# Cross-attention and a folded feed-forward on eight cores: new orders of the loads and of the steps of every engine

## The diff under test

The lists are replaced by others; the code that runs the steps is the same. No matmul, transpose or load is added or taken away. Of ScalarE's steps, nine conversions of weights to the high half go to VectorE (w0.1, w0.3, w1.3, w2.0, wk.2, wk.3, wo.0, wo.1, wq.1) and four come from it (w1.0, w2.1, wq.0, wv.1); six copies of transposed probabilities go from ScalarE to VectorE (copy.0.2, 0.7, 1.5, 2.4, 2.5, 3.0) and four the other way (1.4, 3.1, 3.3, 3.7). Low halves are exchanged between VectorE and GpSimd (w2.0 and w1.0, ctx, wq.2, wo.0, wo.2 to VectorE; w0.3, w1.3, w2.1, w2.2, w2.3, wo.3, wq.1, wv.2 to GpSimd). The normalisations xnorm.3.0, xnorm.3.1, ynorm.1.1, ynorm.2.0 and ynorm.2.1 go from VectorE to GpSimd; ynorm.3.0 and res2.2.1 come from it.

```diff
--- before.py
+++ after.py
@@ -60,61 +60,61 @@
 
 
 LOADS = """
-w0.0 w1.0 w1.1 wk.3 w0.1 x0 w1.2 w0.2 wk.0 w0.3 w1.3 ctx w2.1 wk.1 w2.3 wk.2 w2.2 w2.0 x1 bk wq.0 wq.3 wq.2 wq.1
-wo.3 wo.0 wv.3 wv.0 x2 wo.2 wv.2 bo bv bq wv.1 bf wo.1 x3
+w0.0 w1.0 w0.1 w1.1 x0 w0.2 w1.2 w0.3 w2.2 w1.3 wk.0 wk.1 ctx wk.3 w2.3 wk.2 w2.1 w2.0 bq wq.2 x1 wq.0 bk wv.1 wq.1
+wo.3 wq.3 bo wo.2 bv x2 wv.0 wv.2 wo.0 bf x3 wo.1 wv.3
 """
 ORDER = {
     "tensor": """
-        WH.0.0 W.0.0 HOLD.0.0 HOLD.0.1 WH.0.1 W.0.1 HOLD.0.2 WH.0.2 W.0.2 WH.0.3 W.0.3 XT.0.0 XT.0.1 K.0.0 K.0.1
-        K.0.2 K.0.3 W.1.0 W.1.1 W.1.2 W.1.3 KT.0.0 Q.0.0 Q.0.1 XT.1.0 Q.0.2 Q.0.3 XT.1.1 S.0.0 Q.1.0 Q.1.1 Q.1.2
-        Q.1.3 XT.2.0 XT.2.1 S.0.1 V.0.0 T.0.0 T.0.1 Q.2.0 Q.2.1 T.0.2 S.1.0 T.0.3 T.0.4 T.0.5 T.0.6 Q.2.2 Q.2.3
-        T.0.7 X.0.0 S.1.1 X.0.1 XT.3.0 O.0.0 O.0.1 XT.3.1 S.2.0 Z.0.0 T.1.4 T.1.5 F.0.0 T.1.6 T.1.7 Q.3.0 Q.3.1
-        Q.3.2 X.1.0 X.1.1 S.2.1 Q.3.3 O.1.0 O.1.1 T.2.4 Z.0.1 S.3.0 Z.1.0 F.0.1 F.1.0 T.2.5 T.2.6 T.2.7 T.3.0 X.2.0
-        X.2.1 S.3.1 T.3.1 O.2.0 Z.1.1 O.2.1 F.1.1 T.3.2 T.3.3 T.3.4 T.3.5 T.3.6 T.3.7 X.3.0 X.3.1 Z.2.0 O.3.0 O.3.1
-        Z.2.1 F.2.0 Z.3.0 F.2.1 Z.3.1 F.3.0 F.3.1 F.3.2
-""",
+        HOLD.0.0 WH.0.0 HOLD.0.1 W.0.0 WH.0.1 HOLD.0.2 W.0.1 WH.0.2 W.0.2 WH.0.3 W.0.3 K.0.0 K.0.1 XT.0.0 XT.0.1 K.0.2
+        K.0.3 W.1.0 W.1.1 W.1.2 W.1.3 Q.0.0 Q.0.1 XT.1.0 KT.0.0 Q.0.2 XT.1.1 Q.0.3 S.0.0 Q.1.0 Q.1.1 XT.2.0 Q.1.2 Q.1.3
+        XT.2.1 S.0.1 V.0.0 T.0.0 T.0.1 Q.2.0 T.0.2 Q.2.1 S.1.0 T.0.3 T.0.4 T.0.5 T.0.6 Q.2.2 Q.2.3 T.0.7 X.0.0 S.1.1
+        X.0.1 XT.3.0 XT.3.1 O.0.0 O.0.1 S.2.0 T.1.4 Z.0.0 Q.3.0 T.1.5 F.0.0 T.1.6 T.1.7 Q.3.1 X.1.0 X.1.1 S.2.1 O.1.0
+        O.1.1 Z.0.1 T.2.4 Q.3.2 S.3.0 Z.1.0 T.2.5 F.0.1 Q.3.3 T.2.6 T.2.7 F.1.0 X.2.0 X.2.1 S.3.1 T.3.0 T.3.1 O.2.0
+        Z.1.1 O.2.1 T.3.2 T.3.3 T.3.4 T.3.5 F.1.1 T.3.6 T.3.7 X.3.0 X.3.1 Z.2.0 O.3.0 O.3.1 Z.2.1 F.2.0 Z.3.0 F.2.1
+        Z.3.1 F.3.0 F.3.1 F.3.2
+    """,
     "scalar": """
-        hi.wk.3 hi.w0.1 hi.w1.2 hi.wk.0 hi.w0.3 hi.w1.3 hi.ctx.0 hi.wk.1 hi.w2.3 hi.wk.2 fhi.0.0 fhi.0.1 hi.w2.0
-        fhi.0.2 fhi.0.3 fhi.1.0 xhi.0.0 xhi.0.1 fhi.1.1 hi.wq.1 hi.wq.3 hi.wo.0 fhi.1.2 fhi.1.3 qhi.0.0 qhi.0.1
-        khi.0.0 hi.wo.2 qhi.0.2 xhi.1.0 xhi.1.1 qhi.0.3 exp.0.0 exp.0.1 qhi.1.0 qhi.1.1 exp.0.2 exp.0.3 qhi.1.2
-        qhi.1.3 xhi.2.0 xhi.2.1 hi.wo.1 exp.0.4 exp.0.5 exp.0.6 exp.0.7 copy.0.1 qhi.2.0 qhi.2.1 copy.0.2 exp.1.0
-        exp.1.1 exp.1.2 exp.1.3 copy.0.7 qhi.2.2 qhi.2.3 chi.0.0 chi.0.1 exp.1.4 exp.1.5 exp.1.6 exp.1.7 xhi.3.0
-        xhi.3.1 zhi.0.0 copy.1.5 exp.2.0 exp.2.1 exp.2.2 exp.2.3 qhi.3.0 qhi.3.1 qhi.3.2 tanh.0.0 chi.1.0 chi.1.1
-        exp.2.4 exp.2.5 qhi.3.3 exp.2.6 exp.2.7 zhi.0.1 zhi.1.0 copy.2.4 exp.3.0 exp.3.1 exp.3.2 copy.2.5 tanh.0.1
-        exp.3.3 chi.2.0 chi.2.1 copy.3.0 tanh.1.0 exp.3.4 exp.3.5 zhi.1.1 exp.3.6 exp.3.7 copy.3.2 tanh.1.1 copy.3.4
-        copy.3.5 copy.3.6 chi.3.0 chi.3.1 zhi.2.0 zhi.2.1 zhi.3.0 tanh.2.0 tanh.2.1 zhi.3.1 tanh.3.0 tanh.3.1
-        tanh.3.2
-""",
+        hi.w1.0 hi.w1.2 hi.wk.0 hi.wk.1 hi.ctx.0 fhi.0.0 hi.w2.3 fhi.0.1 hi.w2.1 fhi.0.2 fhi.0.3 fhi.1.0 xhi.0.0
+        hi.wv.1 hi.wq.0 fhi.1.1 xhi.0.1 hi.wq.3 fhi.1.2 qhi.0.0 fhi.1.3 qhi.0.1 khi.0.0 qhi.0.2 xhi.1.0 hi.wo.2 xhi.1.1
+        qhi.0.3 exp.0.0 qhi.1.0 exp.0.1 exp.0.2 qhi.1.1 exp.0.3 xhi.2.0 qhi.1.2 qhi.1.3 xhi.2.1 exp.0.4 exp.0.5 exp.0.6
+        exp.0.7 qhi.2.0 qhi.2.1 copy.0.1 exp.1.0 exp.1.1 exp.1.2 exp.1.3 qhi.2.2 qhi.2.3 chi.0.0 chi.0.1 exp.1.4
+        exp.1.5 exp.1.6 exp.1.7 xhi.3.0 xhi.3.1 copy.1.4 zhi.0.0 qhi.3.0 exp.2.0 exp.2.1 exp.2.2 exp.2.3 tanh.0.0
+        qhi.3.1 chi.1.0 chi.1.1 exp.2.4 exp.2.5 exp.2.6 exp.2.7 zhi.0.1 zhi.1.0 qhi.3.2 exp.3.0 exp.3.1 qhi.3.3
+        tanh.0.1 exp.3.2 exp.3.3 tanh.1.0 chi.2.0 chi.2.1 exp.3.4 copy.3.1 exp.3.5 exp.3.6 zhi.1.1 exp.3.7 copy.3.2
+        copy.3.4 copy.3.5 copy.3.3 copy.3.6 copy.3.7 tanh.1.1 chi.3.0 chi.3.1 zhi.2.0 zhi.2.1 tanh.2.0 zhi.3.0 zhi.3.1
+        tanh.2.1 tanh.3.0 tanh.3.1 tanh.3.2
+    """,
     "vector": """
-        hi.w0.0 hi.w1.0 hi.w1.1 lo.wk.3 xstat.0.0 hi.w0.2 lo.w1.2 lo.w0.2 xnorm.0.0 lo.wk.0 lo.w0.3 lo.w1.3 hi.w2.1
-        xnorm.0.1 lo.w2.1 lo.wk.1 lo.w2.3 hi.w2.2 lo.wk.2 lo.w2.2 flo.0.0 flo.0.1 flo.0.2 flo.0.3 xstat.1.0 hi.wq.2
-        flo.1.0 kbias.0.0 xnorm.1.1 xnorm.1.0 hi.wq.0 lo.wq.1 lo.wq.3 lo.wq.0 xlo.0.0 xlo.0.1 xstat.2.0 hi.wv.3
-        hi.wv.0 flo.1.1 hi.wv.2 flo.1.2 flo.1.3 klo.0.0 qlo.0.0 qlo.0.1 qlo.0.2 xnorm.2.0 xlo.1.0 xlo.1.1 max.0.0
-        max.0.1 max.0.2 max.0.3 qlo.0.3 lo.wv.2 xnorm.2.1 qlo.1.0 qlo.1.1 hi.wo.3 hi.wv.1 rec.0.0 xstat.3.0 lo.wo.3
-        rec.0.1 rec.0.2 qlo.1.2 qlo.1.3 max.0.4 max.0.5 xlo.2.0 max.0.6 xlo.2.1 max.0.7 rec.0.3 rec.0.4 rec.0.5
-        vals.0.0 copy.0.0 xnorm.3.0 rec.0.6 rec.0.7 qlo.2.0 qlo.2.1 max.1.0 max.1.1 copy.0.3 copy.0.4 rec.1.0
-        max.1.2 max.1.3 rec.1.1 copy.0.5 copy.0.6 rec.1.2 tp.1.0 tp.1.1 rec.1.3 tp.1.2 qlo.2.2 qlo.2.3 tp.1.3
-        max.1.4 max.1.5 clo.0.0 clo.0.1 max.1.6 max.1.7 xnorm.3.1 res.0.0 ystat.0.0 ynorm.0.0 rec.1.4 rec.1.5
-        rec.1.6 rec.1.7 xlo.3.0 xlo.3.1 res.0.1 zlo.0.0 copy.1.4 max.2.0 max.2.1 max.2.2 max.2.3 arg.0.0 rec.2.0
-        rec.2.1 ystat.0.1 copy.1.6 copy.1.7 rec.2.2 tp.2.0 rec.2.3 qlo.3.0 qlo.3.1 qlo.3.2 res2.0.0 tp.2.1 tp.2.2
-        tp.2.3 clo.1.0 max.2.4 max.2.5 clo.1.1 rec.2.4 max.2.6 max.2.7 res.1.0 ystat.1.0 ynorm.0.1 qlo.3.3 ynorm.1.0
-        res.1.1 rec.2.5 rec.2.6 max.3.0 max.3.1 rec.2.7 zlo.0.1 zlo.1.0 max.3.2 max.3.3 rec.3.0 ystat.1.1 rec.3.1
-        arg.0.1 arg.1.0 copy.2.6 copy.2.7 rec.3.2 rec.3.3 clo.2.0 clo.2.1 max.3.4 ynorm.1.1 max.3.5 max.3.6 max.3.7
-        rec.3.4 rec.3.5 copy.3.1 zlo.1.1 res.2.0 rec.3.6 rec.3.7 res.2.1 ystat.2.0 ystat.2.1 arg.1.1 copy.3.3
-        res2.1.1 copy.3.7 ynorm.2.0 clo.3.0 ynorm.2.1 clo.3.1 res.3.0 ystat.3.0 zlo.2.0 zlo.2.1 res.3.1 ystat.3.1
-        zlo.3.0 ynorm.3.1 arg.2.0 arg.2.1 res2.2.0 zlo.3.1 arg.3.0 arg.3.1 arg.3.2 res2.3.1 res2.3.2
-""",
+        hi.w0.0 lo.w1.0 hi.w0.1 hi.w1.1 xstat.0.0 hi.w0.2 lo.w0.2 lo.w1.2 hi.w0.3 hi.w2.2 hi.w1.3 xnorm.0.1 lo.wk.0
+        xnorm.0.0 lo.wk.1 lo.ctx.0 hi.wk.3 lo.wk.3 flo.0.0 hi.wk.2 lo.wk.2 hi.w2.0 lo.w2.0 flo.0.1 flo.0.2 flo.0.3
+        hi.wq.2 xstat.1.0 hi.wq.1 flo.1.0 xlo.0.0 hi.wo.3 lo.wq.2 lo.wq.0 xnorm.1.0 lo.wq.3 xlo.0.1 xnorm.1.1 flo.1.1
+        kbias.0.0 flo.1.2 xstat.2.0 qlo.0.0 qlo.0.1 flo.1.3 klo.0.0 hi.wv.2 hi.wv.0 qlo.0.2 xlo.1.0 hi.wo.0 max.0.0
+        xlo.1.1 max.0.1 hi.wv.3 qlo.0.3 rec.0.0 xnorm.2.0 max.0.2 xnorm.2.1 qlo.1.0 max.0.3 rec.0.1 qlo.1.1 xstat.3.0
+        xlo.2.0 rec.0.2 rec.0.3 max.0.4 max.0.5 qlo.1.2 qlo.1.3 max.0.6 xlo.2.1 max.0.7 rec.0.4 vals.0.0 rec.0.5
+        copy.0.0 lo.wo.0 hi.wo.1 copy.0.2 qlo.2.0 rec.0.6 rec.0.7 qlo.2.1 max.1.0 copy.0.3 max.1.1 copy.0.4 max.1.2
+        max.1.3 rec.1.0 copy.0.5 copy.0.6 rec.1.1 lo.wo.2 rec.1.2 tp.1.0 tp.1.1 qlo.2.2 copy.0.7 clo.0.0 qlo.2.3
+        max.1.4 max.1.5 rec.1.3 tp.1.2 clo.0.1 max.1.6 max.1.7 tp.1.3 res.0.0 rec.1.4 ystat.0.0 rec.1.5 ynorm.0.0
+        xlo.3.0 rec.1.6 xlo.3.1 res.0.1 ystat.0.1 max.2.0 rec.1.7 max.2.1 qlo.3.0 zlo.0.0 max.2.2 copy.1.5 rec.2.0
+        arg.0.0 rec.2.1 max.2.3 copy.1.6 rec.2.2 copy.1.7 ynorm.0.1 tp.2.0 qlo.3.1 clo.1.0 rec.2.3 clo.1.1 res2.0.0
+        max.2.4 tp.2.1 max.2.5 max.2.6 tp.2.2 tp.2.3 rec.2.4 max.2.7 res.1.0 ystat.1.0 rec.2.5 rec.2.6 copy.2.4 res.1.1
+        ynorm.1.0 zlo.0.1 max.3.0 max.3.1 zlo.1.0 rec.2.7 qlo.3.2 ystat.1.1 rec.3.0 arg.0.1 copy.2.5 rec.3.1 max.3.2
+        max.3.3 qlo.3.3 rec.3.2 copy.2.7 copy.2.6 arg.1.0 clo.2.0 rec.3.3 max.3.4 clo.2.1 max.3.5 copy.3.0 rec.3.4
+        max.3.6 max.3.7 rec.3.5 res.2.0 rec.3.6 zlo.1.1 res.2.1 ystat.2.0 rec.3.7 arg.1.1 res2.1.1 clo.3.0 clo.3.1
+        ystat.2.1 res.3.0 zlo.2.0 ystat.3.0 res.3.1 ynorm.3.0 ystat.3.1 arg.2.0 zlo.2.1 ynorm.3.1 zlo.3.0 res2.2.0
+        arg.2.1 res2.2.1 zlo.3.1 arg.3.0 arg.3.1 arg.3.2 res2.3.1 res2.3.2
+    """,
     "gpsimd": """
-        lo.w0.0 lo.w1.0 lo.w1.1 lo.w0.1 xrstd.0.0 lo.ctx.0 lo.w2.0 lo.wq.2 xrstd.1.0 lo.wv.3 xrstd.2.0 lo.wo.0
-        bias.0.0 bias.0.1 bias.1.0 lo.wo.2 lo.wv.0 lo.wv.1 xrstd.3.0 norm.0.0 norm.0.1 norm.0.2 lo.wo.1 bias.1.1
-        norm.0.3 norm.0.4 norm.0.5 norm.0.6 norm.0.7 norm.1.0 norm.1.1 norm.1.2 norm.1.3 yrstd.0.0 norm.1.4 norm.1.5
-        norm.1.6 norm.1.7 norm.2.0 norm.2.1 norm.2.2 norm.2.3 norm.2.4 yrstd.0.1 yrstd.1.0 norm.2.5 norm.2.6
-        norm.2.7 norm.3.0 norm.3.1 yrstd.1.1 res2.0.1 norm.3.2 norm.3.3 bias.2.0 bias.2.1 bias.3.0 norm.3.4 norm.3.5
-        res2.1.0 norm.3.6 norm.3.7 bias.3.1 yrstd.2.0 yrstd.2.1 yrstd.3.0 ynorm.3.0 yrstd.3.1 res2.2.1 res2.3.0
-""",
+        lo.w0.0 lo.w0.1 lo.w1.1 xrstd.0.0 lo.w0.3 lo.w1.3 lo.w2.2 lo.w2.3 lo.w2.1 lo.wq.1 xrstd.1.0 lo.wv.1 lo.wv.2
+        bias.0.0 lo.wv.0 xrstd.2.0 lo.wv.3 bias.0.1 lo.wo.3 norm.0.0 bias.1.0 norm.0.1 bias.1.1 xrstd.3.0 norm.0.2
+        norm.0.3 norm.0.4 norm.0.5 norm.0.6 xnorm.3.0 lo.wo.1 norm.0.7 norm.1.0 norm.1.1 norm.1.2 xnorm.3.1 norm.1.3
```

(7 more changed lines are left out.)

## The program it belongs to

```python
def _layernorm(x, axis=-1, eps=1e-05):
    m = jnp.mean(x, axis=axis, keepdims=True)
    v = jnp.var(x, axis=axis, keepdims=True)
    return (x - m) / jnp.sqrt(v + eps)
# x: (4, 2048, 512) f32; ctx_1024: (4, 128, 512) f32; 16 heads of 32; all weights 512 wide
def _L0_xattn_ref(q, k, v, in_proj_weight, in_proj_bias, out_w, out_b):
    qp = q @ w_q.T + b_q
    kp = k @ w_k.T + b_k
    vp = v @ w_v.T + b_v
    ...
    attn = jnp.einsum('bhtd,bhsd->bhts', qh, kh) * scale
    attn = jax.nn.softmax(attn, axis=-1)
    ctx = jnp.einsum('bhts,bhsd->bhtd', attn, vh)
    ...
    return ctx @ out_w.T + out_b
def _L0_ffn_ref(x, weight, aux_weight1, aux_weight2, bias):
    h = jnp.einsum('btc,cd->btd', x, weight)
    h = jnp.einsum('btc,cd->btd', h, aux_weight1)
    h = jnp.einsum('btc,cd->btd', h, aux_weight2)
    return jnp.tanh(h + bias)
x = x + _L0_xattn_ref(_layernorm(x, axis=-1), ctx_1024, ctx_1024, ...)
x = x + _L0_ffn_ref(_layernorm(x, axis=-1), ...)
```

## The kernel as it stood

| | before |
|---|---|
| median of 3 executions | 151.1 us (150.84 to 153.1) |
| profiled execution, span of the slowest core | 149.0 us (cores 147.9 to 149.0) |
| mean granted TensorE clock, die 0 and die 1 | 0.993 and 0.996 |
| PE busy | 141.7 us, 95% |
| PEld busy | 119.9 us, 80% |
| DVE busy | 117.9 us, 79% |
| ACT busy | 90.7 us, 61% |
| POOL busy | 75.4 us, 51% |

### One profiled run, no edit

One profiled execution on the slowest core, in us unless ns is written; L12 is line 12 of the kernel. 1 busy time (PEld: TensorE's weight loads), 2 busy tenths in 40 slices (PEclk: granted clock), 3 DMA queues, 4 the chain that ended last, 5 costly groups with the idle time before them and its releaser, 6 DMA issues.

```text
span 149.0 us, 3445 instructions; the slowest of 8 cores (147.9 to 149.0 us)
## 1 busy us (share of the span) xinstructions
PE 141.7 (95%) x1222; PEld 119.9 (80%) x1222; DVE 117.9 (79%) x247; ACT 90.7 (61%) x342; POOL 75.4 (51%) x77
## 2 busy tenths in 40 slices
PE   7999999999999899999999999999999999999960
PEld 7977776889999889877888979888878895888860
DVE  1549799799999998999979889889668796467550
ACT  3034580652569999797965993959888856011430
POOL 1762311504992899772066550446699990071330
PEclk9999999999999999999999999999999999999996
DMA  5999999999100000002947005836020012000214
GB/s 143 179 331 307 292 346 352 308 290 298 45 4 2 4 0 0 7 0 49 202 98 218 7 2 142 185 69 244 0 75 0 3 68 75 0 0 0 75 70 141
DMA packets 8224, 17.26 MB, mean 116 GB/s; under 512 B 1040, under 2 KB 1296, under 8 KB 7952
## 3 DMA queue, kind: packets, MB, share of 16 engines
q1 hardware_dynamic: 8208, 17.05, 39.0%
HBM read 12.85 MB, written 4.19 MB: 114 GB/s over the span
## 4 chain that ended last, share of the span: by engine, by line
PE 71%; DMA 7%; SPq 6%; ACT 6%; DVE 5%; issue 2%; POOL 1%; DVEq 0%; ACTq 0%
PE ps L662 49%; PE ps L760 7%; DMA w_raw<-in_w 7%; PE ps L771 6%; SPq L414 5%; PE ps L788 5%; ACT probs L491 4%; PE ps L684 3%; DVE neg_max L561 1%; POOL w_lo L301 1%; DVE xn L308 1%; ACT q L512 1%; DVE xn_t L576 1%; DVE q L581 0%; SPq L403 0%
## 5 line engine op out<-in xcount | busy, mean ns | idle before, releaser
L491 ACT ACTIVATE probs<-ps,neg_max 128x128 f32<-128x128 f32 x128 | 45.1, 403 | 6.5 <-DVE neg_max L561 6.5
L465 POOL TENSOR_TENSOR probs<-probs,rden 128x512 f32<-128x512 f32 x32 | 32.8, 1046 | 15.0 <-DVE rden L566 15.0
L491 ACT ACTIVATION_READ_ACCUMULATOR probs<-ps,neg_max 128x1 f32 x128 | 31.0, 242 | 0.0
L561 DVE TENSOR_REDUCE neg_max<-ps 128x4 f32<-128x512 f32 x32 | 20.3, 677 | 0.8 <-PE ps L760 0.8
L662 PE MATMUL ps<-xn_t,wq_hi 128*128 128x256 f32 x128 | 19.7, 285 | 0.1
L662 PE MATMUL ps<-wo_hi,ctx_o 128*128 128x512 f32 x64 | 17.1, 396 | 0.4 <-ACT ctx_o L499 0.2
L662 PEld LDWEIGHTS ps<-xn_t,wq_hi 128*128 128x128 f32 x128 | 16.7, 188 | 0.6 <-DVE probs_t L392 0.3
L459 POOL TENSOR_TENSOR rstd<-ve,minus_half 128x1 f32<-128x1 f32 x8 | 4.6, 582 | 18.6 <-DVE ve L625 18.6
L662 PEld LDWEIGHTS ps<-wo_hi,ctx_o 128*128 128x128 f32 x64 | 11.6, 188 | 3.0 <-issue 0.8
L760 PEld LDWEIGHTS ps<-keys,q 32*128 32x128 f32 x384 | 11.4, 186 | 2.6 <-issue 2.6
L760 PE MATMUL ps<-keys,q 32*128 32x128 f32 x384 | 12.5, 274 | 0.5 <-ACT probs L491 0.4
(11 more groups left out here) (106 smaller groups left out, 311.4 us busy)
## 6 DMA issues: line engine op xcount, KB each, us to landing
w_raw<-in_w SPq DMA_DIRECT2D x8, 256.0 KB, 9.2
x_sb<-in_x SPq DMA_DIRECT2D x4, 512.0 KB, 11.8
passed<-probs SPq DMA_DIRECT2D x8, 256.0 KB, 4.8
probs_t<-passed SPq DMA_DIRECT2D x2, 1024.0 KB, 5.9
out_y<-work SPq DMA_DIRECT2D x7, 256.0 KB, 2.5
w_raw<-in_w_t SPq DMA_DIRECT2D x4, 256.0 KB, 7.0
wk_raw<-in_wk_t SPq DMA_DIRECT2D x4, 256.0 KB, 8.9
wq_raw<-in_wq_t SPq DMA_DIRECT2D x4, 256.0 KB, 11.8
```

What stands on the lines that cost most here:

```text
L465: nc.gpsimd.tensor_tensor(unit(t, n), unit(t, n), by_row, ALU.mult).then_inc(norm_done, 1)
L491: last = nc.scalar.activation(unit(t, n)[:, :, i], scores, ACT.Exp, bias=neg_max[:, n, i:i + 1], accum_out=den[:, n, i:i + 1])
L561: nc.vector.tensor_reduce(neg_max[:, n], by_slot(ps[:, SCORE_BANKS[n % HG]]), AX.X, ALU.max, negate=True).then_inc(max_done, 1)
```

## On the chip

Slower: a run takes 13.0% more time than it did.

The changed kernel takes 170.64 us (170.58 to 170.68) where the kernel before takes 151.12: the ratio is 1.130, with a 95% interval of 1.128 to 1.132. The measured time is again some 2 us above the span of the slowest core.

What follows compares the result with a forecast made beforehand. TensorE was taken to bound the kernel almost everywhere, busy for 141.7 of 149.0 us, so only its idle time could be won: 151.1 - 0.85 - 0.1 = 150.15 us, predicted as 150.1 us, range 148.8 to 152.0.

Steps and rivals of the forecast that it cites:

- The saving of 0.85 us at the start of the second fold: Last w2 chunk's conversion and low half, both moved to VectorE: 1.08 us replaces 1.93 us ahead of the feed-forward weights' fold.
- The later moves, put at zero: After the fold, conversions, copies and normalisations only change between engines with slack on average; claimed to cost or save nothing.
- this way to slower: Steps in strict order wait behind others; eight score groups losing 0.5 us each give about 154 us; slower by over 2%: 0.07.
- The 0.1 us at the second score group: Part of the 0.40 us wait for the exponentials, to be won by newly interleaving exponentials and query conversions.

Runs made afterwards that it cites:

- before, later orders of the change: Changed kernel with the load order and early steps of the kernel before, then the changed order; 164.03 to 165.77 us, 173.69 and 173.86 with a fallen pair.
- before, one wait more: Kernel before, with TensorE taking the third key chunk only once all of w2's low halves are there; 153.12 us.
- before, two waits more: Kernel before, first key product waiting for the first fold's second high half, third for its third low half; 153.61 to 155.09 us, fallen 169.49 to 169.79.
- before, three waits more: Kernel before, W.0.3's second passes awaiting w2.2's high half, K.0.0 w2.0's, K.0.2 the first fold's low halves; 156.27 to 157.19 us, fallen 173.31 and 173.53.

## Review

### Why the prediction was wrong

Predicted were 150.1 us (148.8 to 152.0); measured were 170.6. The main cause is a granted TensorE clock of 0.81 from about 29 us to the end. In one and the same execution, cores whose clock stayed took 155.4 to 157.9 us and the fallen ones 168.0 to 168.8: about 12.9 of the 19.5 us of loss. The rest, some 6.7 us, are waits and a late start that the new orders make at full clock.

1. **The clock.** The prediction took every matmul at the duration of the trace before, where the clock was 1.00 in nearly all stretches, and didn't name the clock at all. That step failed most. In the changed kernel the same 109 us, 31 to 140 us, hold 969 recorded matmuls instead of 1062, and groups of four take 1.22 us instead of 1.07. The changed kernel fell in 10 of 10 executions, that is, some of its cores had this lower clock; the kernel before fell in 5 of 44, and when it falls it takes 167.4 to 168.5 us. So among fallen runs the new orders cost only some 3 us: a slower TensorE waits less for the others, with 0.8 us of waits behind the start of the second fold (the product of the folded weights with w2) in a fallen core against 5.5 us in an undisturbed one of nearly the same schedule.

   The Trainium skill, page "TensorE: Matmul & The Clock Gate", section "Seeing it yourself", tells of a peak-current limiter that takes a whole die to 13/16 of the clock once three of its cores run dense matmuls. The level agrees (0.81 here). The reach and the condition don't: pairs of cores fell while the other pair of the same die stayed at 1.00, and the kernel before, dense on all eight cores, stayed at 1.00 in 39 of 44 executions. Here the measurement decides. By that rule the kernel before would have taken 167.5 us each time.

2. **What makes it fall is only partly settled.** The best comparison was made on one chip. There the changed kernel fell in 6 of 6 executions. With five low halves given back from GpSimd to VectorE and some waits behind 42 us mended it fell in 0 of 4, and the kernel before in 1 of 11. The later mends can't act on a fall at 29 us, so the five low halves are what matters. How they act isn't shown. The suspicion was TensorE's idle time just before the dense second fold, 0.45, 1.02 and 1.78 us with these low halves on GpSimd. All runs together (TensorE's busy time from 16 to 25 us is that of the slowest traced core; the last column counts executions in which a fallen core has the mean clock of 0.84 to 0.85 that the changed kernel shows, the others have 0.82):

   | kernel | busy in 16 to 25 us | fallen | with 0.84 to 0.85 |
   |---|---|---|---|
   | changed | 5.74, in a second trace 6.37 | 10 of 10 | 10 |
   | changed, idle time filled in part with dummy matmuls | 7.30 | 2 of 4 | 1 |
   | changed, idle time filled | 8.95 | 2 of 6 | 0 |
   | changed, five low halves back on VectorE | 7.20 | 2 of 4 | 0 |
   | the same with later waits mended | 6.91 | 0 of 4 | 0 |
   | before | 8.63 | 5 of 44 | 1 |
   | before, later orders of the change | 8.86 | 2 of 5 | 0 |
   | before, one wait more | 7.00 | 0 of 4 | 0 |
   | before, two waits more | 5.56, other cores 6.54 to 7.32 | 3 of 6 | 0 |
   | before, three waits more | 5.32, partly at 1.2 GHz | 2 of 8 | 0 |

   Each kernel with less idle time than the changed one fell less often, which speaks for the idle time. But the filled kernels ran on other chips than the changed one, so the chip is a rival that no run excludes. The other direction failed: waits put into the kernel before never gave a mean of 0.84, and 5 fallen executions of 18 can't be told from 5 of 44. None of these waits copied the idle time of the changed kernel, so they don't refute it either. Nor is it known what brings about the falls with the lower mean, which came with 8.95 of 9 us busy too.

3. **The saving of 0.85 us at the start of the second fold.** The prediction gave the last two steps ahead of it, the conversion of w2's last chunk and its low half, VectorE's durations in place of ScalarE's and GpSimd's. The durations were right: 0.42 us and 0.69 us. The step that failed is the assumption that VectorE would be there when the chunk landed. It began at 24.14 us, since its earlier steps had been stretched. The change gives GpSimd five low halves (w0.3, w1.3, w2.1, w2.2, w2.3), and beside them a low half on VectorE takes 1.73 us instead of 0.68 and a normalisation 1.52 instead of 0.54. The fold began at 25.82 us instead of the forecast 22.4, and 2.59 us later than before. With these five given back to VectorE, more work for it, its operations took 0.69 us again and the fold began at 24.20 us. That is still 0.97 us later than before: VectorE had no idle time there, so the new order of its steps makes it late by itself too. (The chunk is the eighteenth load in both orders and not the nineteenth, which changes nothing.)

   The Trainium skill, page "SBUF — State Buffer", section "Who interferes with whom", says of VectorE and GpSimd that the port pair they share is held by one of them for a whole instruction while the other blocks fully, and that a VectorE instruction with two SBUF inputs is among those that contend with a GpSimd one that reads SBUF. The trace agrees: the low half (two SBUF inputs) waits 1.05 us, the fold's low half that reads PSUM takes 0.68 us beside GpSimd.

4. **The later moves, put at zero.** The prediction argued that these engines have slack on average. On average they have, but single steps came late: low halves of the transposed normalised tile (1.0 us at TensorE), a normalisation (0.5), the last copy of tile 0's probabilities (1.1), a normalisation of the second half on VectorE (0.9). At full clock the waits sum to 5.5 us behind the start of the fold, where the kernel before has 0.8. The stretch from the start of the fold to the end grew in step: 125.8 us with 0.8 us of idle time before, 128.7 with 3.6 after some were mended, 131.2 with 7.0 unmended. The prediction did name this way to slower, waits by steps in strict order, and priced it at 4.0 us (0.5 at each of eight score groups, 154 us in all) with a chance of 0.07. The added waits measured 4.7 us, so the size was near, but they stood ahead of queries, transposes, a context and an output projection, and none at a score group.

5. **The 0.1 us at the second score group** doesn't matter: the wait of 0.40 us there was gone where the changed orders ran at full clock, and larger ones stood around it.

### What to carry over

Where TensorE is 95% busy, as here, a new order has little to win and much to lose: look for the steps that come last at each wait, not at the engines' average slack, and don't hand GpSimd SBUF work in a stretch where VectorE's steps are on the path. Read the granted clock of every core before anything else, since a lower one can be most of a difference. Compare the undisturbed cores of the same execution with the fallen ones to take the clock and the schedule apart. Count executions, and compare counts of the same chip: a thing that happens in some of them is only shown by many.

### What the runs showed of the hardware

- TensorE's granted clock can fall to 0.81 at some 29 us into a run and stay there to the end. It fell in pairs of neighbouring cores, not dies: cores 2 and 3 at 0.84 on average beside cores 0 and 1 at 1.00 and 0.98. A fall is worth 12.9 us of 155.6 in the changed kernel and 16.4 us of 151 in the kernel before.
- It is a matter of chance with odds that the schedule shifts. On one chip 6 of 6 executions of the changed kernel fell, and 0 of 4 once five low halves were back on VectorE; over all chips it was 10 of 10 against 5 of 44 of the kernel before.
- Another thing is the fall to 1.2 GHz. Behind 1.8 to 2.4 us without work it came on four cores of one execution, from 24 us to between 27 and 28 on the slowest, and not on the four others, which had been idle for 1.6 to 2.0 us. In another kernel a core stayed at 1.00 behind 2.95 us.
- A VectorE operation of 0.68 us with two SBUF inputs takes 1.72 to 1.73 us when GpSimd has just begun a low half of its own on SBUF; one that reads PSUM stays at 0.68.
